# One gather in 54 of a graph kernel's node rows: from POOL to 128 single-row transfers of SyncE

### What does this kernel compute?

```python
x0 = layernorm(x)
for l in range(3):
    xr = jnp.einsum('nd,rde->rne', x0, W_rel[l])
    msg = xr[edge_type, src]
    agg = jax.ops.segment_sum(msg, dst, num_segments=6250)
    x0 = jax.nn.relu(agg + x0 @ W_root[l] + bias[l])
x = x + x0
x = x + lns_ffn(layernorm(x))      # weight 256 x 256
```

### Which lines change?

SyncE no longer loads the node tiles. At the start it loads the source indices of the last 128 edges of every odd group into a row of SBUF, `far_idx` (29 groups; the last of them, which the edges do not fill, has zeros there). In each layer it then goes through the 29 odd groups: it waits until the preceding odd group's last triple was consumed, reads 16 indices at a time into registers, and issues one transfer of one row (two pieces of 512 bytes) for each. They land in a tile of their own, `far_rows`, of which there is one. POOL leaves out the 27th gather of each odd group. TensorE's last product of a group has two forms, chosen by a branch on the group's parity; the odd form waits for the 26 gathers and the 128 rows and reads `far_rows` for the third chunk. ScalarE issues the next node tile's load behind its copy of the last one, with the tile's number read from `meta_row`, which has a thirteenth column for it. At a layer's end SyncE loads the next weights after its wait for the stored tiles, not ahead of it.

```diff
+FETCHED = GROUPS // 2
+HALF = P // 2
+LOADS = 16
...
+        far_idx = sb("far_idx", [1, FETCHED * P], i32)
+        far_rows = sb("far_rows", [P, D], fp32)
...
+            sp.wait_ge(far_idx_set, 1)
+            full_groups = src[0:(GROUPS - 1) * TPG * TE].rearrange("(g e) -> g e", e=TPG * TE)
+            sp.dma_start(far_idx[0:1, 0:(FETCHED - 1) * P].rearrange("o (g e) -> o g e", e=P),
+                         full_groups[1::2, TPG * TE - P:TPG * TE].unsqueeze(0)).then_inc(far_idx_loaded, 16)
...
             sp.wait_ge(turned, 10)
             load_weights(0)
+            sp.wait_ge(far_idx_loaded, 16)
 
             for layer in range(L):
                 if layer == 0:
                     sp.wait_ge(first_stored, 16 * XCHUNKS)
                 else:
+                    sp.wait_ge(out_ready, layer * GROUPS)
                     sp.wait_ge(stored, 16 * TILES * layer)
-
-                def load_tile(g, tile):
-                    sp.wait_ge(xT_ps_ready, layer * GROUPS + g + 1)
+                    load_weights(layer)
+                with sp.Fori(0, FETCHED) as i:
+
+                    sp.wait_ge(onehot_ready, i * (2 * TPG) + (layer * TRIPLES + AHEAD))
                     sp.sem_inc(sp_mark, 1)
-                    sp.dma_start(x_tile[:, :], tables[layer % 2][ds(tile * P, P), :]).then_inc(x_tile_loaded, 16)
-
-                with sp.Fori(0, TILES) as g:
-                    load_tile(g, g)
-                with sp.Fori(TILES, GROUPS) as g:
-                    load_tile(g, TILES - 1)
-                if layer < L - 1:
-                    sp.wait_ge(out_ready, (layer + 1) * GROUPS)
-                    load_weights(layer + 1)
+                    for q in range(P // LOADS):
+                        _, nodes = nc.values_load_multi_w_load_instructions(
+                            far_idx[0:1, ds(i * P + q * LOADS, LOADS)], engines=[SP], min_val=0, max_val=N - 1,
+                            skip_runtime_bounds_check_because="sources are nodes")
+                        for m in range(LOADS):
+                            p = q * LOADS + m
+                            sp.dma_start(far_rows[p:p + 1, :].rearrange("o (a b) -> o a b", a=2),
+                                         tables[layer % 2][ds(nodes[m], 1), :].rearrange("o (a b) -> o a b", a=2)
+                                         ).then_inc(far_fetched[layer][p // HALF], 16)
...
-                        for j in range(CH):
+                        for j in range(CH - 1 if g % 2 and k == TPG - 1 else CH):
...
-            def products(to, hot, k):
+            def products(to, hot, k, far=False):
 
                 for h in range(KH):
                     for j in range(CH):
                         s = (k * CH + j) * D + h * P
-                        last = nc.tensor.matmul(to[:, h, :], rows[:, s:s + P], hot[:, j, :], start=(j == 0), stop=(j == CH - 1))
+                        of = far_rows[:, h * P:(h + 1) * P] if far and j == CH - 1 else rows[:, s:s + P]
+                        last = nc.tensor.matmul(to[:, h, :], of, hot[:, j, :], start=(j == 0), stop=(j == CH - 1))
                 return last
 
...
-                    pe.wait_ge(gathered[k], gg * (16 * CH) + 16 * CH)
                     pe.wait_ge(agg_added, n + 1)
                     pe.sem_inc(pe_mark, 1)
-                    products(seg[k % 3], onehot[:, k % AHEAD, :, :], k).then_inc(seg_ready, 1)
-                    extra_products(layer, k, more)
+                    if k < TPG - 1:
+                        pe.wait_ge(gathered[k], gg * (16 * CH) + 16 * CH)
+                        pe.sem_inc(pe_mark, 1)
+                        products(seg[k % 3], onehot[:, k % AHEAD, :, :], k).then_inc(seg_ready, 1)
+                        extra_products(layer, k, more)
+                    else:
+
+                        before = layer * 16 * (GROUPS * CH - FETCHED)
+                        with pe.If((g & 1) > 0):
+                            pe.wait_ge(gathered[k], g * (16 * CH - 8) + (before + 16 * CH - 8))
+                            for h in range(2):
+                                pe.wait_ge(far_fetched[layer][h], g * (8 * HALF) + 8 * HALF)
+                            pe.sem_inc(pe_mark, 1)
+                            products(seg[k % 3], onehot[:, k % AHEAD, :, :], k, True).then_inc(seg_ready, 1)
+                            extra_products(layer, k, more, True)
+                            pe.sem_inc(pe_mark, 1)
+                        with pe.Else():
+                            pe.wait_ge(gathered[k], g * (16 * CH - 8) + (before + 16 * CH))
+                            pe.sem_inc(pe_mark, 1)
+                            products(seg[k % 3], onehot[:, k % AHEAD, :, :], k).then_inc(seg_ready, 1)
+                            extra_products(layer, k, more)
+                            pe.sem_inc(pe_mark, 1)
                     if k == TPG // 2:
-                        turn(gg)
+                        turn(layer, g)
...
                 nc.scalar.copy(xT[:, :, :], xT_ps).then_inc(xT_ready, 1)
+
+                tile = act.value_load(meta_row[0:1, ds(g * META + (TPG + 3), 1)], min_val=0, max_val=TILES - 1)
+                act.dma_start(x_tile[:, :], tables[layer % 2][ds(tile * P, P), :]).then_inc(x_tile_loaded, 16)
...
+            def first_tile(layer):
+                if layer:
+                    act.wait_ge(stored, 16 * TILES * layer)
+                    act.wait_ge(x_tile_loaded, 16 * (GROUPS + 1) * layer)
+                act.dma_start(x_tile[:, :], tables[layer % 2][0:P, :]).then_inc(x_tile_loaded, 16)
+
             for layer in range(L - 1):
+                first_tile(layer)
```

More of the change, by code:

```diff
@@ L27 @@
 NO_TYPE = 1 << 17
-META = 12
+META = 13
 XC = 6
@@ L32 @@
 LOG_EPS = 1e-8
-assert TRIPLES == FULL_TRIPLES + 2 and 0 < TAIL < TE and BLOCKS == FULL_BLOCKS + 1 and TILES == XC * XCHUNKS + 1
+FETCHED = GROUPS // 2
+HALF = P // 2
+LOADS = 16
+assert GROUPS == 2 * FETCHED and TRIPLES == FULL_TRIPLES + 2 and 0 < TAIL < TE and BLOCKS == FULL_BLOCKS + 1 and TILES == XC * XCHUNKS + 1
 assert WIN * R == P and GROUPS > TILES
@@ L42, in gnn_ffn @@
     AX = mybir.AxisListType.X
-    DVE = mybir.EngineType.DVE
+    DVE, SP = mybir.EngineType.DVE, mybir.EngineType.SP
     ds = bass.ds
@@ L199, in gnn_ffn @@
         gathered = [sem(f"gathered{k}") for k in range(TPG)]
+        far_idx_set = sem("far_idx_set")
+        far_idx_loaded = sem("far_idx_loaded")
+        far_fetched = [[sem(f"far_fetched{l}_{h}") for h in range(2)] for l in range(L)]
         onehot_ready = sem("onehot_ready")
@@ L377, in products, with extra_products @@
                         s = (k * CH + j) * D + h * P
-                        last = nc.tensor.matmul(to[:, h, :], rows[:, s:s + P], hot[:, j, :], start=(j == 0), stop=(j == CH - 1))
+                        of = far_rows[:, h * P:(h + 1) * P] if far and j == CH - 1 else rows[:, s:s + P]
+                        last = nc.tensor.matmul(to[:, h, :], of, hot[:, j, :], start=(j == 0), stop=(j == CH - 1))
                 return last
-            def extra_products(layer, k, more):
+            def extra_products(layer, k, more, far=False):
                 with pe.If(more > 0):
@@ L388, in extra_products @@
                             pe.sem_inc(pe_mark, 1)
-                            products(extra_ps, onehot_x, k).then_inc(seg_x_ready, 1)
+                            products(extra_ps, onehot_x, k, far).then_inc(seg_x_ready, 1)
                             pe.wait_ge(sums_x_ready, done + 1)
@@ L396, in extra_products, with turn @@
                             pe.reg_add(extras, extras, 1)
-            def turn(gg):
-                pe.wait_ge(x_tile_loaded, gg * 16 + 16)
+            def turn(layer, g):
+                gg = g + layer * GROUPS
+                pe.wait_ge(x_tile_loaded, g * 16 + (layer * 16 * (GROUPS + 1) + 16))
                 pe.wait_ge(root_used, gg + 1)
@@ L529, in _ @@
             act.wait_ge(ends_loaded, 16)
+            act.wait_ge(meta_loaded, 16)
             def group(layer, g):
@@ L561, in _ @@
                     act.sem_inc(act_mark, 1)
+            first_tile(L - 1)
             act.dma_start(xres[:, :], x[0:P, :]).then_inc(x_res_loaded, 16)
@@ L590, in _ @@
             act.wait_ge(x_res_loaded, 16 * (TILES + 1))
+            act.wait_ge(x_tile_loaded, 16 * (GROUPS + 1) * L)
         @block.vector
@@ L608, in _ @@
             nc.vector.memset(end_row[0:1, 0:1], 0)
+            nc.vector.memset(far_idx[0:1, (FETCHED - 1) * P:FETCHED * P], 0).then_inc(far_idx_set, 1)
             nc.vector.memset(agg[:, :, :, :], 0.0).then_inc(agg_zeroed, 1)
@@ L700, in _ @@
             chained(nc.vector.tensor_single_scalar(g_meta[:, TPG:TPG + 1], g_f[:, 0:1], float(TILES), ALU.min))
+            chained(nc.vector.tensor_scalar(g_meta[:, TPG + 3:TPG + 4], g_f[:, 0:1], 1.0, float(TILES - 1), ALU.add, ALU.min))
             dve.sem_inc(meta_ready, 1)
```

### Where does the old version spend its time?

How to read it: one execution, slowest core, us unless ns; L and a number is a source line. 1 busy time by engine, 2 the same in 40 slices (tenths; PEclk the granted TensorE clock), 3 DMA queues, 4 the chain that set the end, 5 groups by cost and what they waited for, 6 DMA issues and landing times.

```text
span 6073.4 us, 92029 instructions
## 1 busy us (share of the span) xinstructions
PE 4328.4 (71%) x25951; PEld 3878.3 (64%) x25952; DVE 1953.8 (32%) x4692; ACT 634.1 (10%) x866; POOL 4480.5 (74%) x4734
## 2 busy tenths in 40 slices
PE   3777677776776667677777677667777777777776
PEld 2666666666666566666666666656666666666666
DVE  4222222222222222222222222223434334344433
ACT  3100001010101000010001000001111111111111
POOL 4777777777777677777777777767777777777775
PEclk7989889889889898888988988988888888888888
DMA  6333333333333333333333333333334334333433
GB/s 170 111 112 111 113 110 112 111 113 111 112 112 112 110 112 112 112 113 111 112 112 111 112 111 113 111 113 113 115 113 116 113 114 115 114 114 114 116 112 89
DMA packets 301255, 688.40 MB, mean 113 GB/s; under 512 B 81897, under 2 KB 150718, under 8 KB 301198
## 3 DMA queue, kind: packets, MB, share of 16 engines
q0 software_dynamic: 225840, 616.18, 35.4%
q1 hardware_dynamic: 47098, 45.91, 2.6%
q10 hardware_dynamic: 28260, 25.77, 1.3%
HBM read 661.86 MB, written 25.68 MB: 113 GB/s over the span
## 4 chain that ended last, share of the span: by engine, by line
PE 58%; issue 21%; DVEq 12%; DVE 7%; ACT 1%; DMA 1%; POOL 0%; SPq 0%; ACTq 0%; POOLq 0%
PE bank L378 31%; PE bank L432 21%; PE bank L424 3%; DVEq L760 2%; DVEq L763 2%; PE bank L485 2%; DVE onehot L708 2%; DVEq L764 2%; DVEq L765 2%; DVEq L793 1%; DVEq L792 1%; PE bank L404 1%; DVE acc L788 1%; PE bank L481 1%; DVEq L795 1%
## 5 line engine op out<-in xcount | busy, mean ns | idle before, releaser
L362 POOL DMA_INDIRECT rows<-node_table,idx x4698 | 4466.4, 951 | 1484.3 <-issue 1391.0
L378 PE MATMUL bank<-onehot,rows 128*128 128x128 f32 x18792 | 2703.2, 308 | 1320.1 <-issue 807.9
L378 PEld LDWEIGHTS bank<-onehot,rows 128*128 128x128 f32 x18792 | 2561.4, 220 | 1467.2 <-issue 1459.9
L774 DVE TENSOR_TENSOR agg<-bank,agg 128x256 f32 x1566 | 662.6, 423 | 2566.7 <-PE bank L378 2011.8
L432 PE MATMUL bank<-wrel,agg 128*128 128x256 f32 x5568 | 1251.2, 383 | 106.4 <-issue 105.7
L432 PEld LDWEIGHTS bank<-wrel,agg 128*128 128x128 f32 x5568 | 1050.4, 191 | 314.5 <-issue 178.4
L708 DVE TENSOR_TENSOR onehot<-bank,key 128x384 f32<-128x384 f32 x1569 | 866.8, 553 | 1.3 <-issue 1.3
L538 ACT COPY agg<-zero_col 128x2304 f32<-128x2304 f32 x174 | 367.4, 2111 | 3395.4 <-PE bank L432 3395.4
L787 DVE SCALAR_TENSOR_TENSOR acc<-bank,in_first,acc 128x256 f32 x174 | 84.2, 484 | 1258.3 <-PE bank L432 1258.3
L535 ACT COPY xT<-bank 128x256 f32<-128x256 f32 x174 | 64.8, 372 | 1700.4 <-PE bank L404 1700.4
L424 PE MATMUL bank<-wroot,xT 128*128 128x256 f32 x696 | 214.6, 439 | 0.0
(11 more groups left out here) (136 smaller groups left out, 654.6 us busy)
## 6 DMA issues: line engine op xcount, KB each, us to landing
rows<-node_table,idx POOLq DMA_INDIRECT x4698, 2.7
x_tile<-node_table SPq DMA_DIRECT2D x174, 128.0 KB
node_table<-new_x ACTq DMA_DIRECT2D x98, 128.0 KB, 2.1
x_in<-in_x_dram SPq DMA_DIRECT2D x8, 768.0 KB, 11.1
wrel<-in_L_gnn_W_rel_dram SPq DMA_DIRECT2D x6, 1024.0 KB, 8.1
xres<-in_x_dram ACTq DMA_DIRECT2D x48, 128.0 KB
out_dram<-res ACTq DMA_DIRECT2D x48, 128.0 KB
node_table<-x_in SPq DMA_DIRECT2D x7, 768.0 KB, 3.7
```

What stands on the lines that cost most here:

```text
L362: pool.indirect_dma_start(rows[:, s:s + D], None, tables[layer % 2], bass.IndirectOffsetOnAxis(ap=idx[:, g * TPG + k, j:j + 1], axis=0),). ...
L378: last = nc.tensor.matmul(to[:, h, :], rows[:, s:s + P], hot[:, j, :], start=(j == 0), stop=(j == CH - 1))
L774: nc.vector.tensor_tensor(window, seg[k % 3].rearrange("p h (r w) -> p h r w", r=R), window, ALU.add).then_inc(agg_added, 1)
```

### How long did it take before?

| | us |
|---|---|
| median of three runs (lowest, highest) | 6074.73 (6069.67, 6075.58) |
| the profiled execution, its own time | 6075.39 |
| its span | 6073.4 |
| POOL busy | 4480.5 (74%) |
| TensorE busy, products and all | 4328.4 (71%) |
| VectorE busy | 1953.8 (32%) |
| ScalarE busy | 634.1 (10%) |
| TensorE clock granted, mean | 0.873 |
| DMA packets of software / hardware queues | 35.4% / 3.9% of 16 engines' span |

### Faster or slower?

The kernel now needs 3.0% more time.

The changed kernel takes 6,255.98 us (median of eight runs, 6,250.01 to 6,262.78) against 6,074.74 us before: the ratio is 1.0301, with a 95% interval of 1.029 to 1.0312. It is 181 us slower. The profiled execution took 6,258.4 us, its span 6,256.6 us; the granted TensorE clock fell from 0.873 to 0.834, with TensorE waiting more.

A forecast was written before the change was run, and what follows sets the result against it. POOL's gathers were taken to bound the kernel, with SyncE's 62 us a pair hidden under POOL's 66.6 us at most. The sum was 6,075 - 109 + 3 = 5,969 us, range 5,950 to 6,200 us.

The forecast's parts named there:

- POOL paces the kernel before: On POOL: its 4,698 gathers, at 1.257 us each, set the pace; a pair of groups takes 67.8 us at most.
- 87 fewer gathers: On POOL: one gather less in each odd group, 87 x 1.257 = 109 us straight off its chain.
- SyncE needs 57 us to issue 128 rows: On SyncE, per pair of groups: 46 us for rows plus 11 us for register loads.
- The rows, put at 46 us: On SyncE, per pair of groups: 128 issues at 0.36 us a row.
- The eight loads of 16 registers: On SyncE, per pair of groups: 1.3 to 1.5 us each, eight times, 11 us.
- Landing, product and addition: In SyncE's loop, before the buffer is free again: some 5 us, making 62 us a pair of groups.
- the margin: SyncE's 62 us against POOL's 66.6 us at most per pair of groups: it fits, with little to spare.
- The prediction's own rival: On SyncE: 0.45 us a row, 74 us a pair, sets the pace; about 6,620 us; chance of slower 0.26.
- TensorE's branches, and the node tile on ScalarE: On TensorE and ScalarE: the few extra branches and the moved node-tile load are hidden, as TensorE waits for rows.
- SyncE's later start at layer ends: On SyncE at layer ends: adds 3 us to the kernel's time.

### Why was the prediction wrong?

Forecast were 5,969 us, 109 us saved on POOL's chain with SyncE's part hidden, in a range of 5,950 to 6,200 us; measured were 6,255.98 us.

The main cause of the 181 us is SyncE's loop. It fetches 128 rows into one tile, and may start again only when TensorE and VectorE have used them up. In the trace a turn takes 69.9 us (median 69.3 and 69.7 us in the first two layers), while POOL's 53 gathers need 66.4 us, so in those layers SyncE sets the pace of all. Shown by the runs: with a second tile for the rows, and all else as it was, the kernel took 6,047.39 us in place of 6,255.98; with POOL's saved gathers put back and the single tile kept, it took 6,252.80 us. The second tile took 64, 73 and 44 us off POOL's gathers in the three layers and 31 us off its waits at the layer ends. In the third layer SyncE's rows lay ready in 21 of 28 turns before TensorE came to them, and a turn took 71.9 us: there SyncE starts late because TensorE uses the tile late. How the 44 us come about in that layer was not separated further.

Step by step:

- POOL paces the kernel before, at 1.257 us a gather, and 87 fewer gathers are worth 109 us. Right in the first two layers: with the loop opened by the second tile their gathers took 35.6 and 34.2 us less than before, where 29 gathers are worth 36.3 us. Wrong in the third, where each finished tile passes through the feed-forward: with the loop opened and the short register load back, its gathers took 1,973.0 us against 1,975.9 us before. There POOL's waits for one-hots were 53.7 us, against 24.9 us before: TensorE and VectorE free its places too slowly for POOL to use what it saves. The trace before had hints, which were passed over: that layer took 12 to 13 us more than the others though it has the same gathers, and the chain that ended last held TensorE for 58% and POOL for 0%.
- SyncE needs 57 us to issue 128 rows. This is the term that failed first. It took 63.8 us. The rows, put at 46 us, took 54.7 us: a row costs 0.41 us and not 0.36, 0.43 us with the gaps around the loads, for beside the issue (0.225 us) and a move (0.029 us) there is an address calculation (0.037 us) and a gap after each of the three. The eight loads of 16 registers, put at 11 us, took 1.14 us each, 9.1 us.
- Landing, product and addition add about 5 us, since there is one tile. The 5 us stood there without a row to show them. The mechanism was right, and so was the sum's form; it measured 6.1 us. 1.3 us of that is TensorE's clock: after 12.80 and 13.57 us without work the twelve matmuls of the product took 2.90 us at a granted clock of 0.50, where twelve take 1.58 us at 1.00. Together 69.9 us stands where 62 us were forecast, and the margin was 4.6 us against POOL's 66.6. The prediction's own rival, that SyncE sets the pace with 0.45 us a row and 74 us a turn, named the true mechanism; the truth lay between, and nearer to the rival.
- The rival's time, about 6,620 us, was too high: 87 x 69.9 = 6,081 us and some 180 us outside give 6,261 us, and 6,256 was measured; the form of the sum was right and the size of the turn too large. That it comes within 5 us is in part luck, since its two terms are off in opposite ways: from first to last gather the three layers took 6,058.5 us, 69.6 us for each of the 87 turns, and the rest of the span was 198 us.
- TensorE's branches, and the node tile on ScalarE, are hidden. Borne out for the transfers and the node tile in the first two layers: with all rows fetched but not read, their gathers took 1,959.8 and 1,959.6 us, against 1,963.5 and 1,963.1 before. But a side effect of moving the node tile was missed altogether. Its number made a group's record 13 words long in place of 12, and VectorE's load of nine registers then took 2.07 us and more in three groups of four, in place of 0.85 us. Padding the record to 16 words took the kernel with two tiles from 6,047.39 to 5,992.56 us, and the changed kernel to 6,207.32 us. It costs about 50 us, nearly all in the third layer.
- SyncE's later start at layer ends costs 3 us. POOL's waits at the two layer ends grew from 45.0 to 67.4 us; with two tiles they were 36.7 us. So the growth goes with the single tile, as the last rows of a layer come late, and not with the order of the weights' load, which was the same. That the waits are 8 us shorter than before with two tiles was not forecast; what shortens them is not shown.

The account: with neither cost the kernel takes 5,992.56 us, about 1.4% less than before. The record of 13 words adds some 50 us, and the single tile 6,207.32 - 5,992.56 = 215 us.

What stays open: whether the third layer would gain with a shorter feed-forward chain; and how much ScalarE's load of the node tiles costs by itself in that layer, which was not tried.

### What carries over to other kernels?

When work is handed to a second engine, write its turn as a closed loop, with the wait for its own buffer to come free, and compare that with the pace of the engine it relieves. Where the two are within a tenth, a cost of 0.05 us per item, 128 times, decides the sign. A second buffer takes the way back out of the turn; here it was worth 209 us for 1 KB per partition. And a gain counted over all stages needs each stage looked at for its own limit: the same 29 gathers won 35 us in two layers and 3 us in the third. A consumer that stands idle may also come back slower: here TensorE took 1.3 us more for the product behind its wait, inside the very loop that it waited for.

### What did the runs show of the hardware?

- A load of nine registers from SBUF took 0.84 to 0.92 us where the words began at a multiple of 16 bytes in every group (records of 48 or 64 bytes), and 2.07 to 2.58 us in three groups of four with records of 52 bytes. Loads of one register from the same records, at words 9 to 11, took 0.30 to 0.31 us (medians) at either stride. Of such loads, the Trainium skill ("DMA: Bandwidth & Descriptors", section "Latency and other measured facts") gives a floor of about 600 ns for `tensor_load`; the traces of the two kernels show medians of 314 and 309 ns for the first of them, and they decide. Sixteen registers, at records of 512 bytes in parts of 64, took 1.14 us.
- One issue on SyncE with its row in a register occupies the queue for 0.225 us, and a row takes 0.41 us in all. 128 of them a turn did not slow POOL's gathers (1.253 us from one to the next, as before) while they ran side by side.
- After 13.57 us without work TensorE's granted clock was 0.50 (1.2 GHz), and twelve products of 128 x 128 in float32 took 2.90 us; at a granted clock of 1.00 twelve took 1.58 us.
